# Edge sum of a graph layer: the bias goes into PSUM by ScalarE, and part of the dot product moves to VectorE

## The chip, the cores and the metric

The kernel runs on one core of one Trainium2 chip. The metric is the device time of one execution in microseconds. Engines are named TensorE (PE in the profile; PEld is its weight load), VectorE (DVE), ScalarE (ACT), GpSimd (POOL) and SyncE (SP).

## The reference, cut to what matters

There are 6250 nodes with 512 features and 100,000 edges. Per edge, the features of one end node are projected, combined with a unit vector of the edge and multiplied by a filter that a small network makes from 20 edge features. The products are summed over the edges of a node.

```python
xs = x[:, :C] @ (W_in2f_s / np.sqrt(C))
xv = jnp.einsum('nci,cf->nfi', x[:, C:].reshape(n, C, 3), W_in2f_v) / np.sqrt(C)
sj, vj = xs[idx_j], xv[idx_j]
u = r_ij / jnp.linalg.norm(r_ij, axis=-1, keepdims=True)
Yv = Y1_SCALE * u
o0a = sj * Y0
o0b = jnp.einsum('efi,ei->ef', vj, Yv) / np.sqrt(3.0)   # the dot product, three terms
h = shifted_softplus(f_ij @ Wf1 + bf1)
W = (h @ Wf2 + bf2) * rcut_ij[:, None]                  # the filter, with its bias bf2
m_s = s2 * W[:, :2 * F]
m_v = (v2.reshape(e, 2 * F, 3) * W[:, 2 * F:4 * F, None]).reshape(e, 6 * F)
agg = jax.ops.segment_sum(x_ij, idx_i, num_segments=n)
```

Only 512 columns of the filter are used (four blocks of 128). Behind the sum stand two small projections and a second, dense stage over the nodes, which the change does not touch.

## The kernel before, in words

Three stages follow one another. `prepare` sorts the edges on VectorE, normalises and projects the nodes into a table in device memory, writes the edges' data there too, and lays out the constants. `sum_edges` walks the sorted edges. `finish` is the dense stage.

`sum_edges` works in 196 groups of four tiles of 128 edges. The order on each engine is written out by hand in a function `body(gr)`; semaphores counted by the class `Steps` tie the engines together. With the group of the current body called g:

- GpSimd: `fetch(g+3)` issues four indirect transfers of edge data (`epay`), then `gather(g+2)` issues four indirect transfers of table rows (`got`, 256 KB each). `fetch(g+3)` waits, among others, for `pay_turned` of group g+1.
- TensorE, for t = 0 to 3: `weights(g, t)` makes the filter of a tile in `ps_w`, first the bias (a bf16 matrix of ones times three bf16 parts of the bias, L796) and then the filter proper (fp32, L797); `add_up` sums a tile that is two tiles older (L811, 6 products, each recorded as two matmuls). Between them stand `hidden(g+1)` at t = 0 (L786, into `ps_h`), `turn_pay(g+2)` at t = 1 (L778, into a bank `ps_t` of its own), and `through_w1` at t = 2 of every second group (L827 to L830). The next `weights` waits for VectorE's message of two tiles before, as `ps_w` has two banks.
- ScalarE: `softplus(g+1)` (L725, L727, L729), `copy_pay(g+2)` (L718), `copy_sums` (L747), which `through_w1` waits for, and `turn(g+1)`: all three products of the dot product, 12 instructions of 128x128 (L738), into `vu`.
- VectorE: `messages(g, t)` (L918, L919, L920), and behind them for group g+1 `columns` (L874), `one_hots` (L881), `scale_hots` (L890), `add_softplus` (L898) and, behind the fourth messages, `dots` (L906, L908: two sums of 128x512). In every second group `add_windows` (L934) adds eight sums into `node_sums`.

A group whose body holds `through_w1` is called long below, the other short.

Of the kernel before, what the change touches and what calls it, by code (L numbers as in the profile page):

```python
# [24 lines left out]
BF16 = mybir.dt.bfloat16  # L25
# [8 lines left out]
C = 128  # L34
# [108 lines left out]
def prepare(nc, a, keep):  # L143


    with ExitStack() as ctx:
# [32 lines left out]
        bias_raw = sb("bias_raw", [1, D])  # L179
        bias_left = sb("bias_left", [1, 3, 4, C])  # L180
        bias_part = sb("bias_part", [1, 3, 4, C], BF16)
# [28 lines left out]
        s_bias_part = sem("s_bias_part")  # L210
# [6 lines left out]
        s_win = sem("s_win")  # L217
# [36 lines left out]
        def _(dve):  # L254
# [44 lines left out]
            def squares():  # L299

                dve.wait_ge(s_sq, 1)
                link(nc.vector.tensor_tensor(rsq[:, 0, :], rsq[:, 0, :], rsq[:, 1, :], ALU.add))
                nc.vector.tensor_tensor(rsq[:, 0, :], rsq[:, 0, :], rsq[:, 2, :], ALU.add).then_inc(s_rsq, 1)
                dve.wait_ge(s_bias, 4)
                for n in range(3):
                    link(nc.vector.tensor_copy(bias_part[:, n, :, :], bias_left[:, n, :, :]))
                    if n < 2:
                        link(nc.vector.tensor_tensor(bias_left[:, n + 1, :, :], bias_left[:, n, :, :], bias_part[:, n, :, :], ALU.subtract))
                dve.sem_inc(s_bias_part, 1)
# [16 lines left out]
            nc.vector.memset(keep["ones"][:, :], 1.0).then_inc(s_const, 1)  # L326
# [123 lines left out]
        def _(pool):  # L450
# [11 lines left out]
            for n in range(3):  # L462
                pool.dma_start(keep["bias3"][n:n + 1, :], bias_part[:, n, :, :].rearrange("p b c -> p (b c)")).then_inc(s_win, 16)
# [5 lines left out]
            pool.wait_ge(s_win, 48)  # L469
# [5 lines left out]
        def _(act):  # L475
            act.dma_start(bias_raw[:, :], a["bf2"][:, 0:D]).then_inc(s_bias_raw, 16)
# [10 lines left out]
            for n, first in enumerate(order):  # L487
                nc.scalar.copy(bias_left[:, 0, n, :], bias_raw[:, first:first + 2 * C - 1:2]).then_inc(s_bias, 1)
# [21 lines left out]
            act.wait_ge(s_const, 5)  # L510
# [99 lines left out]
def sum_edges(nc, a, keep):  # L610

    with ExitStack() as ctx:
# [8 lines left out]
        vu = sb("vu", [T, TPG, 3, C])  # L621
# [18 lines left out]
        pay_copied = Steps(sem("pay_copied"), 1)  # L640
# [4 lines left out]
        h_done = Steps(sem("h_done"), 1)  # L645
        w_made = Steps(sem("w_made"), 8)
# [3 lines left out]
        vu_made = Steps(sem("vu_made"), 4)  # L650
        dot_half = Steps(sem("dot_half"), 1)
        dot_made = Steps(sem("dot_made"), 1)
# [12 lines left out]
        def _(pool):  # L665
# [42 lines left out]
        def _(act):  # L708
            vu_made.start(act)
            sum_copied.start(act)  # L710
            pay_copied.start(act)
            with passes(act) as k:
                def copy_pay(gr):
# [4 lines left out]
                    nc.scalar.copy(payT[gr.slot % 2][:, :], ps_t[:, 0:T]).then_inc(pay_copied.sem, 1)  # L718
# [12 lines left out]
                def turn(gr):  # L731
# [19 lines left out]
                softplus(g0)  # L751
                copy_pay(g0.later(1))
                turn(g0)
# [760 lines left out]
```

## Time and profile before

| what | value |
|---|---|
| device time, three runs | 2951.19 us median (2940.08 to 2953.05) |
| the profiled execution, its time | 2954.29 us |
| the profiled execution, its span | 2952.5 us |
| granted clock of TensorE, mean | 0.961 of full speed |
| PE busy | 2637.6 us, 89% of the span |
| DVE busy | 2039.4 us, 69% |
| ACT busy | 1491.3 us, 51% |
| POOL busy | 1548.4 us, 52% |
| DMA | 312.00 MB, mean 106 GB/s |

A share of busy time is a mean over three unlike stages. `sum_edges` takes most of the span: its messages run from 397.9 to 2584.0 us. What an engine's share is within it has to be read from a stretch of that stage alone, and what a busy instruction costs from how far apart two neighbours start, since records of neighbours overlap.

### The profile page before, as it was taken

To read this page: it belongs to the slowest core of one execution; us is meant where nothing else is said; L and a number is where in the kernel's file an instruction comes from. 1 tells how busy PE (TensorE), PEld (TensorE's weight loads), DVE (VectorE), ACT (ScalarE), POOL (GpSimd) and SP (SyncE) were. 2 spreads that over 40 slices of the span, in tenths; PEclk is the share of its full clock that TensorE was granted. 3 is DMA by queue.
4 is the path that set the end of the run, shared out by engine and by line. 5 is a ranking of instruction groups with operands and counts; after the bars stand their busy time and mean duration, and the time that the engine had idled before them with its cause. 6 is when DMAs were issued, how large, how long until landed. Compare 5 with 4: busy or idle time off the path is not lost. (4 is left out here: it accounts for less than half of the span.)

```text
span 2952.5 us, 55326 instructions
## 1 busy us (share of the span) xinstructions
PE 2637.6 (89%) x16557; PEld 2092.0 (71%) x16557; DVE 2039.4 (69%) x5469; ACT 1491.3 (51%) x3964; POOL 1548.4 (52%) x1634
## 2 busy tenths in 40 slices
PE   0136479999999999999999999999999999959998
PEld 0135458888888888888888888888888888846665
DVE  9866346676666667667676666767766766667774
ACT  6524445555555555555555555555555555433332
POOL 0001276666666666666666666766666666400000
PEclk9988779999999999999999999999999999969997
DMA  3564333333333333333333333333333333212221
GB/s 141 233 275 140 122 93 105 98 99 102 96 104 96 100 105 92 105 98 98 103 96 102 98 99 105 93 104 101 95 105 96 101 100 97 74 51 85 83 86 49
DMA packets 122387, 312.00 MB, mean 106 GB/s; under 512 B 29222, under 2 KB 42983, under 8 KB 121694
## 3 DMA queue, kind: packets, MB, share of 16 engines
q0 software_dynamic: 92176, 244.12, 30.4%
q1 hardware_dynamic: 29436, 66.60, 6.4%
q10 hardware_dynamic: 722, 0.66, 0.1%
q8 instruction: 23, 0.38, 0.0%
q14 instruction: 30, 0.25, 0.0%
HBM read 272.79 MB, written 38.45 MB: 105 GB/s over the span
## 5 line engine op out<-in xcount | busy, mean ns | idle before, releaser
L811 PEld LDWEIGHTS ps_sum<-hot,msg 128*128 128x128 f32 x7840 | 1063.3, 192 | 375.0 <-issue 363.3
L811 PE MATMUL ps_sum<-hot,msg 128*128 128x44 f32 (+1 forms) x7840 | 1124.9, 283 | 0.0
L679 POOL DMA_INDIRECT epay<-pay,ids x784 | 740.6, 945 | 443.4 <-issue 245.0
L689 POOL DMA_INDIRECT got<-table,epay x784 | 765.7, 977 | 238.8 <-issue 232.4
L797 PE MATMUL ps_w<-wf,hT 128*128 128x512 f32 x1568 | 803.9, 594 | 0.0
L918 DVE TENSOR_TENSOR msg<-ps_w,got 128x256 f32<-128x256 f32 x784 | 331.5, 423 | 584.5 <-PE ps_w L797 540.3
L738 ACT ACTIVATE vu<-got,epay 128x128 f32<-128x128 f32 x2352 | 708.9, 393 | 10.4 <-DMA got<-table,epay 10.4
L725 ACT ACTIVATE hT<-ps_h 128x512 f32<-128x512 f32 x196 | 117.1, 597 | 906.1 <-PE ps_h L786 906.1
L920 DVE TENSOR_TENSOR msg<-ps_w,got 128x384 f32<-128x384 f32 x784 | 428.0, 546 | 0.0
L797 PEld LDWEIGHTS ps_w<-wf,hT 128*128 128x128 f32 x1568 | 302.5, 193 | 37.0
L796 PE MATMUL ps_w<-bias,ones 128*128 128x512 bf16 x784 | 301.5, 385 | 11.6 <-DVE msg L920 11.6
L811 PE MATMUL ps_sum<-eq,msg 128*128 128x44 f32 x1568 | 246.9, 240 | 0.0
L811 PEld LDWEIGHTS ps_sum<-eq,msg 128*128 128x128 f32 x1568 | 237.7, 190 | 0.0
L786 PE MATMUL ps_h<-payT,wf 128*128 128x128 f32 x1568 | 224.7, 287 | 0.4 <-ACT payT L718 0.4
L919 DVE TENSOR_TENSOR msg<-ps_w,dot 128x128 f32<-128x128 f32 x784 | 219.0, 279 | 0.0
L565 PE MATMUL ps_key<-ident,key 128*128 128x128 f32 x120 | 26.2, 388 | 188.1 <-DVE key L400 150.8
L786 PEld LDWEIGHTS ps_h<-payT,wf 128*128 128x128 f32 x1568 | 192.6, 193 | 1.7 <-issue 1.0
L1231 PE MATMUL ps_l<-h,l 128*128 128x500 f32 x350 | 179.6, 659 | 0.0
L890 DVE TENSOR_TENSOR hot<-eq,epay 128x704 f32<-128x704 f32 x196 | 172.5, 880 | 6.6 <-DMA epay<-pay,ids 6.6
L565 PEld LDWEIGHTS ps_key<-ident,key 128*128 128x128 f32 x120 | 21.0, 203 | 191.9 <-issue 89.3
L1175 ACT ACTIVATE h<-ps_l,b 128x500 f32<-128x500 f32 x75 | 50.8, 677 | 203.7 <-PE ps_l L1231 203.7
L906 DVE TENSOR_TENSOR dot<-vu 128x512 f32<-128x512 f32 x196 | 136.7, 698 | 14.6 <-ACT vu L738 14.6
(179 smaller groups left out, 2874.3 us busy)
## 6 DMA issues: line engine op xcount, KB each, us to landing
x_t<-in_x SPq DMA_DIRECT2D x100, 250.0 KB
node_sums<-in_edges SPq DMA_DIRECT2D x1, 12544.0 KB, 34.7
pay<-node_sums POOLq DMA_DIRECT2D x1, 12544.0 KB, 36.9
epay<-pay,ids POOLq DMA_INDIRECT x784, 2.4
got<-table,epay POOLq DMA_INDIRECT x784
table<-table_rows POOLq DMA_DIRECT2D x50, 250.0 KB, 4.4
x<-in_x SPq DMA_DIRECT2D x25, 500.0 KB
out<-xl SPq DMA_DIRECT2D x25, 500.0 KB
```

Of the source, the lines that this page charges most:

```text
L679: pool.indirect_dma_start(pay[gr.slot][:, t, :], None, a["pay"], bass.IndirectOffsetOnAxis(ap=ids4[gr.slot][:, t:t + 1], axis=0)).then_inc ...
L689: pool.indirect_dma_start(got[gr.slot][:, t, :, :].rearrange("p b c -> p (b c)"), None, a["table"], bass.IndirectOffsetOnAxis(ap=pay[gr.sl ...
L738: last = nc.scalar.activation(vu[:, t, i, :], got[gr.slot][:, t, 1 + i, :], ACT.Copy, scale=pay[gr.slot][:, t, UNIT + i:UNIT + i + 1])
L786: last = nc.tensor.matmul(ps_h[:, t * T:(t + 1) * T], keep["wf1"][:, t, :], payT[gr.slot % 2][:, :], start=True, stop=True)
L796: nc.tensor.matmul(w, keep["ones"][:, :], keep["bias3"][:, :], start=True, stop=False)
L797: nc.tensor.matmul(w, hT[gr.slot % 2][:, t * T:(t + 1) * T], keep["wf2"][:, :, :].rearrange("p b c -> p (b c)"), start=False, stop=True).t ...
L811: last = nc.tensor.matmul(acc[:, cols, :].rearrange("p b w -> p (b w)"), m[:, b, :], hots.rearrange("p b w -> p (b w)"), start=(t == 0 and ...
L890: nc.vector.tensor_tensor(hot[c][:, :, :, :], eq[c][:, :, :].unsqueeze(2).to_broadcast([T, TPG, 4, WIN]), pay[gr.slot][:, :, RCUT:RCUT + 4 ...
L918: nc.vector.tensor_tensor(m[:, 0:2, :], w[:, 0:2, :], x[:, t, 0:1, :].to_broadcast([T, 2, C]), ALU.mult)
L919: nc.vector.tensor_tensor(m[:, 2, :], w[:, 2, :], dot[gr.slot % 2][:, t, :], ALU.mult)
L920: nc.vector.tensor_tensor(m[:, 3:6, :], w[:, 3:4, :].to_broadcast([T, 3, C]), x[:, t, 1:4, :], ALU.mult).then_inc(msg_made.sem, 1)
L1231: last = nc.tensor.matmul(bank(ch, 3 + b)[:, 0:4 * P], l2[:, w, :], h1[:, i, :], start=(n == 0), stop=(n == len(ins) - 1))
```

## The change

TensorE no longer computes the bias. `prepare` loads the bias into all 128 partitions and ScalarE orders it into `keep["bias"]`; the split into three bf16 parts (five VectorE instructions), its three transfers and the matrix of ones are gone. In `sum_edges` ScalarE copies the bias into a bank of `ps_w` ahead of each tile (`seed`), and the filter's matmul adds to it. `ps_w` has four banks, so the bank of `ps_t` is given up: the turned edge data pass through `ps_h`, and `turn_pay` moves from t = 1 to the end of the body and waits for `h_done`. Four matmuls ahead of the loop open the banks. ScalarE makes the first product of the dot product (four instructions), VectorE multiplies and adds the other two (eight instructions), between the first and the second messages. The order on ScalarE is new.

```diff
-            pool.memset(keep["bias3"][:, :], 0.0).then_inc(s_id, 1)
-            pool.wait_ge(s_id, 3)
-            pool.wait_ge(s_bias_part, 1)
-            for n in range(3):
-                pool.dma_start(keep["bias3"][n:n + 1, :], bias_part[:, n, :, :].rearrange("p b c -> p (b c)")).then_inc(s_win, 16)
...
-            act.dma_start(bias_raw[:, :], a["bf2"][:, 0:D]).then_inc(s_bias_raw, 16)
+            act.dma_start(bias_raw[:, :], a["bf2"][:, 0:D].to_broadcast([C, D])).then_inc(s_bias_raw, 16)
...
-        ps_t = ps("ps_t", [C, 512])
-        ps_w = [ps(f"ps_w{t}", [T, 4, C]) for t in range(2)]
+        ps_w = [ps(f"ps_w{t}", [T, 4, C]) for t in range(TPG)]
...
-                    wait(vu_made, gr.it - 4)
+                    wait(dot_made, gr.it - 4)
...
-                def turn(gr):
+                def first_products(gr):
                     act.wait_ge(s_got[gr.slot], gr.use * 64 + 64)
                     act.wait_ge(s_pay[gr.slot], gr.use * 64 + 64)
-                    dot_made.wait(act, gr.it - 1)
+                    msg_made.wait(act, (gr.it - 2) * TPG + 3)
                     for t in range(TPG):
-                        for i in range(3):
-                            last = nc.scalar.activation(vu[:, t, i, :], got[gr.slot][:, t, 1 + i, :], ACT.Copy,
-                                                        scale=pay[gr.slot][:, t, UNIT + i:UNIT + i + 1])
+                        last = nc.scalar.activation(dot[gr.slot % 2][:, t, :], got[gr.slot][:, t, 1, :], ACT.Copy,
+                                                    scale=pay[gr.slot][:, t, UNIT:UNIT + 1])
                     last.then_inc(vu_made.sem, 1)
+                def seed(gr, t):
+                    msg_made.wait(act, gr.it * TPG + t - TPG)
+                    nc.scalar.copy(ps_w[t][:, :, :], keep["bias"][:, :, :]).then_inc(seeded.sem, 1)
...
                 def body(gr):
+                    seed(gr, TPG - 1)
                     if gr.later(1):
+                        first_products(gr.later(1))
                         softplus(gr.later(1))
-                    if gr.later(2):
-                        copy_pay(gr.later(2))
                     if not gr.first:
                         copy_sums(gr)
                     if gr.later(1):
-                        turn(gr.later(1))
+                        for t in range(TPG - 1):
+                            seed(gr.later(1), t)
+                    if gr.later(2):
+                        copy_pay(gr.later(2))
...
-                    pay_copied.wait(pe, gr.it - 1)
-                    nc.tensor.transpose(ps_t[:, 0:T], pay[gr.slot][:, :, :].rearrange("p t r -> p (t r)"),
+                    h_done.wait(pe, gr.it - 1)
+                    nc.tensor.transpose(ps_h[:, 0:T], pay[gr.slot][:, :, :].rearrange("p t r -> p (t r)"),
...
-                    msg_made.wait(pe, gr.it * TPG + t - 2)
-                    w = ps_w[t % 2][:, :, :].rearrange("p b c -> p (b c)")
-                    nc.tensor.matmul(w, keep["ones"][:, :], keep["bias3"][:, :], start=True, stop=False)
-                    nc.tensor.matmul(w, hT[gr.slot % 2][:, t * T:(t + 1) * T],
+                    seeded.wait(pe, gr.it * TPG + t)
+                    nc.tensor.matmul(ps_w[t][:, :, :].rearrange("p b c -> p (b c)"), hT[gr.slot % 2][:, t * T:(t + 1) * T],
                                      keep["wf2"][:, :, :].rearrange("p b c -> p (b c)"),
-                                     start=False, stop=True).then_inc(w_made.sem, 1)
+                                     start=False, stop=True, skip_group_check=True).then_inc(w_made.sem, 1)
...
-                        if t == 1 and gr.later(2):
+                        if t == 3 and gr.later(2):
                             turn_pay(gr.later(2))
...
-                    nc.vector.tensor_tensor(d[:, :, :], vu[:, :, 0, :], vu[:, :, 1, :], ALU.add).then_inc(dot_half.sem, 1)
-                    dot_half.wait(dve, gr.it)
-                    nc.vector.tensor_tensor(d[:, :, :], d[:, :, :], vu[:, :, 2, :], ALU.add).then_inc(dot_made.sem, 1)
+                    for i, made in ((1, dot_half), (2, dot_made)):
+                        for t in range(TPG):
+                            d = dot[gr.slot % 2][:, t, :]
+                            last = nc.vector.scalar_tensor_tensor(out=d, in0=got[gr.slot][:, t, 1 + i, :],
+                                                                  scalar=pay[gr.slot][:, t, UNIT + i:UNIT + i + 1], in1=d,
+                                                                  op0=ALU.mult, op1=ALU.add)
+                        last.then_inc(made.sem, 1)
+                        if i == 1:
+                            dot_half.wait(dve, gr.it)
...
-                        if t < 3 and gr.later(1):
-                            (columns, one_hots, scale_hots)[t](gr.later(1))
-                        if t == 2 and gr.later(1):
-                            add_softplus(gr.later(1))
-                        if t == 3 and gr.later(1):
-                            dots(gr.later(1))
+                        if gr.later(1):
+                            if t == 0:
+                                columns(gr.later(1))
+                                dots(gr.later(1))
+                            else:
+                                (one_hots, add_softplus, scale_hots)[t - 1](gr.later(1))
```

## Rows read from the trace of the kernel before

**Rows 1.** The page's first part: busy time by engine.

```profile
PE 2637.6 (89%) x16557; PEld 2092.0 (71%) x16557; DVE 2039.4 (69%) x5469; ACT 1491.3 (51%) x3964; POOL 1548.4 (52%) x1634
```

**Rows 2.** Busy time by stretch: PE, PEld, DVE, ACT, POOL, clock, DMA share, GB/s.

```profile
1000.00:1500.00 500.00, 500.00 (x3272) 404.10 (x3271) 348.59 (x896) 272.53 (x762) 344.18 (x359) 1.00 0.38 100
```

**Rows 3.** Instructions on the gathered rows: duration min/median/max, first and last start.

```profile
L918 DVE TENSOR_TENSOR msg<-ps_w,got x784: 409/425/426, 397.9 to 2584.0; 128x256 f32<-128x256 f32 x196
```

**Rows 4.** Timeline of the loop, TensorE: start, length.

```profile
1007.38 0.43 PE L827 MATMUL ps_out<-sums,w 128*128 128x88 f32 x2
...
1008.80 0.38 PE L796 MATMUL ps_w<-bias,ones 128*128 128x512 bf16 x1
...
1009.01 1.02 PE L797 MATMUL ps_w<-wf,hT 128*128 128x512 f32 x2
...
1011.13 0.39 PE L796 MATMUL ps_w<-bias,ones 128*128 128x512 bf16 x1
...
1013.47 1.14 PE L786 MATMUL ps_h<-payT,wf 128*128 128x128 f32 x8
...
1016.78 0.31 PE L778 MATMUL ps_t<-ident,epay 128*128 128x128 f32 x1
...
1023.94 1.14 PE L786 MATMUL ps_h<-payT,wf 128*128 128x128 f32 x8
```

**Rows 5.** Timeline of the loop, GpSimd alone, with idle time before it.

```profile
1017.88 0.94 POOL L679 DMA_INDIRECT epay<-pay,ids  x1 [2.13 <-PE ps_t L778]
...
1026.71 0.94 POOL L689 DMA_INDIRECT got<-table,epay  x1 [0.30 <-issue]
1028.35 0.94 POOL L679 DMA_INDIRECT epay<-pay,ids  x1 [0.69 <-issue]
...
1056.93 1.47 POOL L689 DMA_INDIRECT got<-table,epay  x1 [0.30 <-issue]
```

**Rows 6.** Waits over the whole span: total, times, longest.

```profile
DVE msg L918 <- PE ps_w L797: 540.3, 490, 2.1
...
POOL epay L679 <- PE ps_t L778: 192.1, 95, 2.1
```

**Rows 7.** Groups by line and shape: busy us, mean ns.

```profile
L689 POOL DMA_INDIRECT got<-table,epay x784 | 765.7, 977 | 238.8 <-issue 232.4 <-DVE ids L868 5.8 <-DMA epay<-pay,ids 0.6
L679 POOL DMA_INDIRECT epay<-pay,ids x784 | 740.6, 945 | 443.4 <-issue 245.0 <-PE ps_t L778 192.1 <-DVE ids L868 6.0
L727 ACT ACTIVATE hT<-hT 128x512 f32<-128x512 f32 x196 | 123.6, 631 | 6.2
L1349 DVE SCALAR_TENSOR_TENSOR score<-xl,weight 125x128 f32<-125x128 f32 x25 | 7.3, 292 | 0.9
```

**Rows 8.** Timeline of the loop, VectorE and ScalarE.

```profile
1002.86 0.60 ACT L725 ACTIVATE hT<-ps_h 128x512 f32<-128x512 f32 x1 [3.87 <-PE ps_h L786]
...
1004.16 0.72 ACT L729 ACTIVATE hT<-hT,half 128x512 f32<-128x512 f32 x1
...
1005.40 0.46 ACT L747 COPY sums<-ps_sum 128x352 f32<-128x352 f32 x1
...
1014.31 0.28 DVE L919 TENSOR_TENSOR msg<-ps_w,dot 128x128 f32<-128x128 f32 x1
1014.51 0.55 DVE L920 TENSOR_TENSOR msg<-ps_w,got 128x384 f32<-128x384 f32 x1
```

**Rows 9.** Timeline where the loop begins.

```profile
388.93 0.94 POOL L689 DMA_INDIRECT got<-table,epay  x1 [0.30 <-issue]
...
392.55 3.61 ACT L738 ACTIVATE vu<-got,epay 128x128 f32<-128x128 f32 x12 [10.43 <-DMA got<-table,epay]
```

**Rows 10.** Timeline of VectorE around the long gather issue.

```profile
1056.90 0.68 DVE L906 TENSOR_TENSOR dot<-vu 128x512 f32<-128x512 f32 x1
```

**Rows 11.** Timeline of the preparation: VectorE.

```profile
71.53 0.97 DVE L303 TENSOR_TENSOR rsq<-rsq 128x784 f32<-128x784 f32 x1
...
75.30 0.69 DVE L271 TENSOR_TENSOR key<-key 128x512 f32<-128x512 f32 x1
```

More of the change, by code:

```diff
@@ L487, in _ @@
             for n, first in enumerate(order):
-                nc.scalar.copy(bias_left[:, 0, n, :], bias_raw[:, first:first + 2 * C - 1:2]).then_inc(s_bias, 1)
+                nc.scalar.copy(keep["bias"][:, n, :], bias_raw[:, first:first + 2 * C - 1:2]).then_inc(s_bias, 1)
             def add_up(i):
@@ L509, in _ @@
             squared.wait(act, NT - 1)
-            act.wait_ge(s_const, 5)
+            act.wait_ge(s_const, 4)
             nc.scalar.activation(std[:, :], ssq[:, :], ACT.Sqrt, scale=1.0 / D, bias=eps[0:P, 0:1]).then_inc(s_std, 1)
@@ L639, in sum_edges @@
         pay_turned = Steps(sem("pay_turned"), 2)
-        pay_copied = Steps(sem("pay_copied"), 1)
+        pay_copied = Steps(sem("pay_copied"))
         h_made = Steps(sem("h_made"))
@@ L645, in sum_edges @@
         h_done = Steps(sem("h_done"), 1)
+        s_opened = sem("s_opened")
+        seeded = Steps(sem("seeded"))
         w_made = Steps(sem("w_made"), 8)
@@ L649, in sum_edges @@
         hot_made = Steps(sem("hot_made"), 4)
-        vu_made = Steps(sem("vu_made"), 4)
+        vu_made = Steps(sem("vu_made"))
         dot_half = Steps(sem("dot_half"), 1)
-        dot_made = Steps(sem("dot_made"), 1)
+        dot_made = Steps(sem("dot_made"), 4)
         msg_made = Steps(sem("msg_made"), 16)
@@ L708, in _ @@
         def _(act):
-            vu_made.start(act)
             sum_copied.start(act)
-            pay_copied.start(act)
+            act.wait_ge(s_opened, TPG)
             with passes(act) as k:
@@ L717, in copy_pay @@
                         h_made.wait(act, gr.it - 2)
-                    nc.scalar.copy(payT[gr.slot % 2][:, :], ps_t[:, 0:T]).then_inc(pay_copied.sem, 1)
+                    nc.scalar.copy(payT[gr.slot % 2][:, :], ps_h[:, 0:T]).then_inc(pay_copied.sem, 1)
                 def softplus(gr):
@@ L751, in _ @@
                 softplus(g0)
+                for t in range(TPG - 1):
+                    seed(g0, t)
+                first_products(g0)
                 copy_pay(g0.later(1))
-                turn(g0)
                 def body(gr):
+                    seed(gr, TPG - 1)
                     if gr.later(1):
+                        first_products(gr.later(1))
                         softplus(gr.later(1))
-                    if gr.later(2):
-                        copy_pay(gr.later(2))
                     if not gr.first:
@@ L762, in body @@
                     if gr.later(1):
-                        turn(gr.later(1))
+                        for t in range(TPG - 1):
+                            seed(gr.later(1), t)
+                    if gr.later(2):
+                        copy_pay(gr.later(2))
                 over(act, k, NG, 2, body)
@@ L772, in _ @@
             out_made.start(pe)
+            for w in ps_w:
+                nc.tensor.matmul(w[:, :, :].rearrange("p b c -> p (b c)"), keep["ident"][:, :],
+                                 keep["wf2"][:, :, :].rearrange("p b c -> p (b c)"), start=True, stop=True).then_inc(s_opened, 1)
             with passes(pe) as k:
@@ L783, in hidden @@
                     pay_copied.wait(pe, gr.it)
-                    h_done.wait(pe, gr.it - 1)
                     for t in range(TPG):
@@ L901, in dots @@
                 def dots(gr):
-                    d = dot[gr.slot % 2]
                     vu_made.wait(dve, gr.it)
-                    msg_made.wait(dve, (gr.it - 2) * TPG + 3)
-                    nc.vector.tensor_tensor(d[:, :, :], vu[:, :, 0, :], vu[:, :, 1, :], ALU.add).then_inc(dot_half.sem, 1)
-                    dot_half.wait(dve, gr.it)
-                    nc.vector.tensor_tensor(d[:, :, :], d[:, :, :], vu[:, :, 2, :], ALU.add).then_inc(dot_made.sem, 1)
+                    for i, made in ((1, dot_half), (2, dot_made)):
[7 more added lines that the diff above has]
+                            dot_half.wait(dve, gr.it)
                 def messages(gr, t):
@@ L916, in messages @@
                     sum_made.wait(dve, (gr.it - 1) * TPG + t)
-                    m, w, x = msg[t], ps_w[t % 2], got[gr.slot]
+                    m, w, x = msg[t], ps_w[t], got[gr.slot]
                     nc.vector.tensor_tensor(m[:, 0:2, :], w[:, 0:2, :], x[:, t, 0:1, :].to_broadcast([T, 2, C]), ALU.mult)
@@ L1462, in build @@
                 "wf2": sb("wf2", [C, 4, C]),
-                "bias3": sb("bias3", [C, D], BF16),
-                "ones": sb("ones", [C, C], BF16),
+                "bias": sb("bias", [C, 4, C]),
                 "w1": sb("w1", [C, 4, C]),
```

15 lines of the change are left out of this document (1 added, 14 removed).

## The prediction

> **What bounds the kernel now.** The first part of the page [rows 1] shows TensorE the busiest with 89% of the span, but that mean covers three stages. So the second view is busy time by stretch: in a stretch of the loop TensorE is busy for all of its 500 us at full clock, VectorE 349, ScalarE 273, GpSimd 344 [rows 2]. TensorE never pauses there. The length of a group comes from the first and last messages: 2184 us for 783 steps of a quarter group, so 11.17 us a group [rows 3]. The timeline gives the pattern behind it: from one L786 to the next a short group takes 10.47 us [rows 4], so a long one takes about 11.87.
>
> The view of waits says how far the others are from being the bound. VectorE waits 540.3 us for the filter, 2.76 a group, so it has about 8.4 us of work a group. The wait of GpSimd is the row to look at: 192.1 us in 95 waits of about 2.0, one every second group [rows 6]. From one fetch to the next GpSimd takes 1028.35 - 1017.88 = 10.47 us where it did not wait [rows 5]: the idle 0.69 in front of the second is its ordinary pause there. By durations, four of 0.945 and four of 0.977, seven pauses of 0.30 and one of 0.69, it is 10.48 [rows 5, 7]. "Busy" shows 69% because a pause of 0.3 between two issues does not count as busy. GpSimd is 6% from being the bound itself.
>
> **The change part by part.** *The bias matmul.* Two matmuls that follow start 0.21 us apart (1008.80 to 1009.01; [rows 4]), which is what L796 holds TensorE for; its recorded 0.38 overlaps. Its weight load stands in front of it as the fp32 load will stand in front of L797, so I count nothing for it; the bound is the 0.1 us between the two records of such a load and its matmul either way. Four a group: 0.85 us. TensorE's own floor falls from 11.17 to 10.32 (long 11.0, short 9.6). Alone this would be 0.85 x 195 = 166 us.
>
> *The seeds.* Four ScalarE copies of 512 columns. None into PSUM is on record; 512 columns take 0.60 reading PSUM [rows 8] and 0.63 between SBUF tiles [rows 7]. I take 0.6, 2.4 to 2.5 a group. Eight products of 0.29 leave ScalarE (12 take 3.61; [rows 9]): 2.4. ScalarE's load does not change, and it is busy for about half of the stretch, which hides it. It is its order that counts, below.
>
> *Two of three products on VectorE.* Out go L906 and L908, 0.7 each (the first in [rows 10]). In come eight instructions of 128 columns. The nearest row of the operation takes 0.29 (L1349; [rows 7]); the nearest multiply of 128 columns is followed by the next instruction after 0.20 (L919; [rows 8]). So 0.20 to 0.34 each (the upper end adds 0.05 for the scalar read from a tile, my estimate), 1.6 to 2.8 in all; I take 2.4. VectorE's work becomes 8.4 - 1.4 + 2.4 = 9.4 (8.6 to 9.8), under 10.3, with its slack as cover; without cover each 0.1 us costs 20 us. The Trainium skill (VectorE: DVE Perf Modes, the section on the TRN2 errata) says that the latency of SBUF is paid once an instruction and advises tiles of 512 elements or more. By its formula for fp32, (N+151)/0.96 ns, an estimate of eight instructions is 2.3 us against 1.4 for the two; the trace agrees with the formula (L906 0.68 at 512 columns).
>
> *GpSimd.* It issues the same eight transfers a group, and its floor of 10.47 is above TensorE's new 10.32. So at most 0.70 of the 0.85 can be had: 137 us. This is the first place where the gain stops.
>
> *The later `turn_pay`.* `fetch(g+3)` waits for `pay_turned(g+1)`, which moves from the middle of a body to its end and now waits for `h_done` too, and so for the gathered rows: a ring over two groups. Followed for a long group: turn to fetch 1.10 (1016.78 to 1017.88); fetch to the fourth gather 8.83 (to 1026.71) [rows 4, 5]; from its start to rows at hand 3.62 (388.93 to 392.55 [rows 9], the only place where ScalarE waited for them); four products, three steps of 0.295 and one of 0.39, 1.28; softplus 2.02 (1002.86 to 1004.88) and `copy_sums` 0.46 [rows 8]; `through_w1` 1.42 and the last tile 2.33 - 0.21, from the starts 1007.38, 1008.80 and 1011.13 [rows 4]. With 0.1 for a semaphore the sum is 20.95, 10.5 a group. VectorE's way round from the first products (2.4, two messages of 1.0, one-hots 0.34, softplus 0.68, three waits of 0.1: 5.7) is as long as ScalarE's and TensorE's (6.1), so the length of the eight instructions does not decide. The ring equals GpSimd's floor; every us more in the landing costs 0.5 a group, 98 us.
>
> *A port shared by two engines.* One gather issue took 1.47 us where 0.95 is usual; it starts at 1056.93, just behind L906 at 1056.90, whose two inputs are in SBUF, and ends 0.82 behind L906's end [rows 5, 10]. So an issue that starts inside such an instruction waits for its end. The gathers' mean of 0.977 against 0.945 [rows 7] is this, 0.13 a group. Undisturbed, GpSimd needs 10.34. All eight new instructions have two inputs in SBUF. They stand about 5 us behind the fourth gather's start (3.62 + 1.28), last 2.4 and meet two issues, 1.25 apart. If the issue gets in after one short instruction, it waits 0.1 on average: 0.2 a group. `scale_hots` (L890, 0.88, two inputs in SBUF) comes some 4 us later, and I count another 0.2 for it, between 0 and the 0.5 of the one long case. So GpSimd: 10.34 + 0.4 = 10.74, and the ring (20.95 + 0.3) / 2 = 10.6.
>
> *The preparation.* From the end of L303 at 72.50 to the next step of the sort at 75.30 VectorE does nothing but the split of the bias: 2.8 us [rows 11]. The sort's last turn precedes the last ten tiles of the table, so I count 2.8; the bounds are 0 and 2.8. The bias to 128 partitions, the three transfers less and four opening matmuls (below 8 us, while edge data are still awaited) count nothing.
>
> **The sum.** A group goes from 11.17 to 10.74 as GpSimd becomes the bound: 0.43 x 194 = 83 us, and 2.8. The profiled execution took 2954.3: 2954 - 86 = 2868. It lies 3 us above the median of the runs, so I say 2866.
>
> **The rivals.** A measurement of this kernel tells about 0.5%, 15 us, from no change.
>
> 1. *Nothing collides and the ring is hidden.* GpSimd at 10.34 to 10.47: 2951 - (0.70 to 0.83) x 195 - 3 = 2786 to 2812. For it: an issue that starts before VectorE's instruction loses nothing, and the phase may settle so. With TensorE at 10.32 this is also the case of the full gain. Chance 0.15 up to 2812.
>
> 2. *The rows land late.* The ring becomes the bound: landing 0.7 later than at the start of the loop, where nothing else loads the queues, gives 10.85 to 11.0, 2890 to 2920; at 1.4 later, 11.17, nothing is left. Against it: 38% of DMA time [rows 2]. Chance 0.15 for 2900 to 2936, and part of the 0.08 for no change.
>
> 3. *Slower: the issues wait for whole blocks of four.* The eight instructions follow each other without a wait but for one in the middle. If GpSimd gets the port only there and behind the last, each of two issues waits half of 1.2 us: 10.34 + 1.2 + 0.2 = 11.74, 2951 + 0.57 x 195 - 3 = 3059. It decides from the point where all collisions cost 0.83 a group. For it: the long gather waited until L906 had ended. Against it: it got in between L906 and L908, whose gap is small. Chance 0.15, with 2 to 4% slower. The Trainium skill (GPSIMD Engine Reference, Specifications) speaks against the change here: GpSimd's SBUF interface is shared with VectorE, with contention where VectorE's instruction has two SBUF inputs. By that rule, the trace agrees (1.47 against 0.95); it leaves open which of the two prices holds.
>
> 4. *The change does not reach TensorE,* because a seed is late: the seed of the fourth tile waits for the last message of the group before and is wanted some 7 us later. Chance below 0.02.
>
> **How the numbers follow.** Forecast (2812 to 2900) 0.47; rival 1 0.15; 2900 to 2936 0.15; no change 0.08; slower 0.15. Faster is the sum of the first three, 0.77. The range leaves out the lower third of rival 1 and rival 3: 2800 to 2965. The forecast's own range is 2812 to 2900.
>
> **What would show it.** PE's idle time in the loop is no longer nothing: about 0.4 a group, with the wait at `turn_pay`, at `through_w1` or at the first `weights` of a group. GpSimd's wait for the turned data falls far below 192 us, and from fetch to fetch it takes 10.5 to 10.9. The means of L679 and L689 together rise by 0.05 to 0.1 per issue; at 0.15 or more rival 3 is at work, at 0.94 for both rival 1. ScalarE's first products wait for the DMA in most groups. The eight VectorE instructions follow each other after 0.20 to 0.34 us. It is wrong if GpSimd still waits for TensorE in every second group, or if VectorE no longer waits at all: its work would then be above 10 us.

## The result and the profile after

| | before | changed |
|---|---|---|
| median of 4 runs each | 2951.72 us (2940.08 to 2953.05) | 2850.76 us (2844.98 to 2854.81) |
| ratio, with its 95% interval | | 0.9663 (0.964 to 0.9686) |
| a group of the loop, from the starts of the messages | 11.17 us | 10.67 us |
| first message, last message | 397.9, 2584.0 | 397.1, 2485.3 |

The change saves 101 us where the forecast said 86, and the time lies in the forecast's own range. Behind that number stands one wrong step: what holds the new loop is not the engine that the forecast named.

The page of the changed kernel, busy time by engine:

```profile
PE 2510.5 (88%) x15781; PEld 1987.6 (70%) x15781; DVE 2155.9 (76%) x6639; ACT 1465.0 (51%) x3180; POOL 1596.9 (56%) x1630
```

Against [rows 1], TensorE has lost 776 matmuls and 127 us, VectorE has gained 117 us, and ScalarE's load has hardly changed (26 us less). Busy time in the stretch of [rows 2], now with PE, PEld, DVE, ACT, POOL, then clock, DMA share and GB/s:

```profile
1000.00:1500.00 500.00, 491.78 (x3228) 397.41 (x3227) 392.65 (x1214) 276.71 (x607) 372.00 (x374) 1.00 0.39 105
```

TensorE now has gaps: 8.2 us in 500, or 0.175 a group. It no longer fills the whole loop. The instruction whose starts give the length of a group:

```profile
L912 DVE TENSOR_TENSOR msg<-ps_w,got x784: 403/412/426, 397.1 to 2485.3; 128x256 f32<-128x256 f32 x196
```

Worked out as in the prediction from [rows 3]: 2088.2 us over 195.75 groups, 10.67 us each, 0.50 less than before. Times 195.75 that is 98 us of the 101. The waits of the changed kernel, total, times, longest:

```profile
ACT dot L719 <- DMA got<-table,epay: 427.6, 171, 10.4
DVE dot L897 <- ACT dot L719: 419.2, 195, 12.5
...
POOL epay L662 <- PE ps_h L772: 83.4, 91, 1.4
...
PEld ps_out L817 <- ACT sums L733: 37.5, 50, 0.9
```

ScalarE waits for the gathered rows in 171 of 196 groups, where before it did so for 10.4 us in all, at the start. GpSimd still waits for the turned data (L772) in every second group, 91 times; the sum is less than half of what it was [rows 6]. The groups of instructions that are new or whose price was in dispute, busy us and mean ns, then idle time and what ended it:

```profile
L662 POOL DMA_INDIRECT epay<-pay,ids x784 | 786.7, 1003 | 301.8 <-issue 175.0 <-PE ps_h L772 83.4 <-DVE msg L914 37.5
L672 POOL DMA_INDIRECT got<-table,epay x784 | 770.1, 982 | 238.9 <-issue 234.9 <-PE ps_h L772 2.4 <-DVE dot L897 1.2
L787 PE MATMUL ps_w<-wf,hT 128*128 128x512 f32 x1568 | 832.8, 613 | 0.0
L726 ACT COPY ps_w<-bias 128x512 f32<-128x512 f32 x784 | 462.8, 591 | 285.9 <-DVE msg L914 273.0 <-issue 11.0
L897 DVE SCALAR_TENSOR_TENSOR dot<-got,epay,dot 128x128 f32<-128x128 f32 x1568 | 449.8, 348 | 426.1 <-ACT dot L719 419.2
```

Each fetch and gather issue became slower by 58 and 5 ns against [rows 7], a seed takes 0.59 us, and the eight instructions of the two products on VectorE have a recorded mean of 348 ns. The timeline of the changed kernel shows the ring once around. A ring is a chain of waits that comes back to its own start some groups later, here two; the loop can go no faster than once around it in two groups. Start and length, with the idle time before in brackets:

```profile
1003.46 0.31 PE L772 MATMUL ps_h<-ident,epay 128*128 128x128 f32 x1
...
1004.56 1.60 POOL L662 DMA_INDIRECT epay<-pay,ids  x1 [0.88 <-PE ps_h L772]
...
1013.96 1.58 POOL L672 DMA_INDIRECT got<-table,epay  x1 [0.30 <-issue]
...
1018.08 1.28 ACT L719 ACTIVATE dot<-got,epay 128x128 f32<-128x128 f32 x4 [3.54 <-DMA got<-table,epay]
...
1021.16 0.43 ACT L733 COPY sums<-ps_sum 128x352 f32<-128x352 f32 x1
...
1021.64 0.46 PE L817 MATMUL ps_out<-sums,w 128*128 128x88 f32 x2 [0.70 <-ACT sums L733]
...
1025.20 0.31 PE L772 MATMUL ps_h<-ident,epay 128*128 128x128 f32 x1
...
1026.29 0.94 POOL L662 DMA_INDIRECT epay<-pay,ids  x1 [0.73 <-PE ps_h L772]
```

Turn to fetch 1.10, fetch to the fourth gather 9.40, from its start to the rows at hand 4.12, then products, softplus, the copy of the sums and the projection: back at the turn after 21.74 us and two groups. Three links of this chain end a wait of the next engine: GpSimd waits 0.88 for the turn, ScalarE 3.54 for the rows, TensorE 0.70 for the sums. Over the loop GpSimd waits so once in two groups and ScalarE in nearly every group; none has work enough to fill the time. That is what a ring looks like in a profile. This round is a little long: between 450 and 2450 us, the 92 rounds that pass through a projection take 21.35 on average, two groups of 10.67, and consist of 1.10, 9.13, 3.92 and 7.21 us in the same order.

### The profile page after: what moved, and what is told of

Read it like the earlier page. It is cut to its first block and busy times, and to the rows that moved or that the text cites. A ratio compares the mean times of both kernels' runs of the same rounds, so it can differ in the third digit from the quotient of the medians.

```text
span 2849.7 us, 54642 instructions
## 1 busy us (share of the span) xinstructions
PE 2510.5 (88%) x15781; PEld 1987.6 (70%) x15781; DVE 2155.9 (76%) x6639; ACT 1465.0 (51%) x3180; POOL 1596.9 (56%) x1630
## 5 line engine op out<-in xcount | busy, mean ns | idle before, releaser
L662 POOL DMA_INDIRECT epay<-pay,ids x784 | 786.7, 1003 | 301.8 <-issue 175.0
L787 PE MATMUL ps_w<-wf,hT 128*128 128x512 f32 x1568 | 832.8, 613 | 0.0
L897 DVE SCALAR_TENSOR_TENSOR dot<-got,epay,dot 128x128 f32<-128x128 f32 x1568 | 449.8, 348 | 426.1 <-ACT dot L719 419.2
L726 ACT COPY ps_w<-bias 128x512 f32<-128x512 f32 x784 | 462.8, 591 | 285.9 <-DVE msg L914 273.0
L719 ACT ACTIVATE dot<-got,epay 128x128 f32<-128x128 f32 x784 | 250.4, 390 | 472.5 <-DMA got<-table,epay 427.6
L912 DVE TENSOR_TENSOR msg<-ps_w,got 128x256 f32<-128x256 f32 x784 | 324.1, 413 | 8.4 <-PE ps_w L787 7.7
L787 PEld LDWEIGHTS ps_w<-wf,hT 128*128 128x128 f32 x1568 | 250.2, 195 | 7.8 <-issue 1.1
L880 DVE TENSOR_TENSOR hot<-eq,epay 128x704 f32<-128x704 f32 x196 | 175.3, 894 | 6.6 <-DMA epay<-pay,ids 6.6
L700 ACT COPY payT<-ps_h 128x128 f32<-128x128 f32 x196 | 52.1, 266 | 189.9 <-PE ps_h L772 189.9
```

Of the source, the lines that this page charges most:

```text
L662: pool.indirect_dma_start(pay[gr.slot][:, t, :], None, a["pay"], bass.IndirectOffsetOnAxis(ap=ids4[gr.slot][:, t:t + 1], axis=0)).then_inc ...
L719: last = nc.scalar.activation(dot[gr.slot % 2][:, t, :], got[gr.slot][:, t, 1, :], ACT.Copy, scale=pay[gr.slot][:, t, UNIT:UNIT + 1])
L726: nc.scalar.copy(ps_w[t][:, :, :], keep["bias"][:, :, :]).then_inc(seeded.sem, 1)
L787: nc.tensor.matmul(ps_w[t][:, :, :].rearrange("p b c -> p (b c)"), hT[gr.slot % 2][:, t * T:(t + 1) * T], keep["wf2"][:, :, :].rearrange(" ...
L897: last = nc.vector.scalar_tensor_tensor(out=d, in0=got[gr.slot][:, t, 1 + i, :], scalar=pay[gr.slot][:, t, UNIT + i:UNIT + i + 1], in1=d, ...
L912: nc.vector.tensor_tensor(m[:, 0:2, :], w[:, 0:2, :], x[:, t, 0:1, :].to_broadcast([T, 2, C]), ALU.mult)
```

## The experiments

The question was which of three limits holds the new loop: GpSimd's own pass of four fetches and four gathers, the ring over two groups, or VectorE. All ratios are to the kernel before, with 95% intervals; lengths of a group come from the first and last message of each trace. The kernel before was measured again beside each set, with medians from 2951 to 2953 us, so times of different sets can be compared. Line numbers differ a little between kernels.

### Opening the ring

The fetch of a group waits for a turn four groups back instead of two.

```diff
-        pay_turned = Steps(sem("pay_turned"), 2)
+        pay_turned = Steps(sem("pay_turned"), 4)
...
-                    wait(pay_turned, gr.it - 2)
+                    wait(pay_turned, gr.it - 4)
```

> The changed kernel, but the fetch of edge data waits for the turn of the group four before it instead of two before it, which opens the ring over two groups. Theory A (the ring through the late turn sets the pace, the changed kernel's 10.67 us a group being half of it): GpSimd no longer waits for the turn, its time from fetch to fetch is 9.95 us of pure issue plus 0.4 of collisions with VectorE, and the pace falls to TensorE's, 10.3 to 10.5 us: 30 to 65 us less than the changed kernel, 2785 to 2820. Theory B (GpSimd itself is the bound, 10.34 to 10.74, as the prediction had it): no change, 2845 to 2855. Theory C (TensorE is the bound already): no change, and TensorE's idle time stays at 0.18 us a group.

Measured: 2808.81 us (2803.12 to 2815.61), ratio 0.9532 (0.9505 to 0.9558), 42 us below the changed kernel. The same stretch of this kernel:

```profile
1000.00:1500.00 500.00, 500.00 (x3313) 405.35 (x3312) 408.24 (x1247) 286.96 (x624) 372.78 (x385) 1.00 0.40 107
```

TensorE is busy for all of it again, and a group takes 10.42 us. All the work of GpSimd is still there, eight issues a group, and it fits into 10.42: so GpSimd at 10.74 was not the bound. Two of its rows bear on how the prediction came to its number:

```profile
1005.90 0.95 POOL L672 DMA_INDIRECT got<-table,epay  x1 [0.30 <-issue]
1007.15 0.94 POOL L662 DMA_INDIRECT epay<-pay,ids  x1 [0.30 <-issue]
```

The pause between the last gather and the next fetch, which the prediction took as 0.69, is 0.30 here, like all others. Over the loop this one pause is 0.30 to 1.14, with a median of 0.30 and a mean of 0.48, so GpSimd even has time to wait.

The same edit on the kernel before tells whether that alone would have been worth something:

> The kernel before with the early fetch alone. TensorE is busy for 500 of 500 us there and GpSimd waits on it, so all theories say the same as the kernel before within 0.5%, 2940 to 2965: the wait for the turn only holds back what is ahead anyway. A gain of over 0.5% would say that the early fetch itself, and not the change, is worth something.

Measured: 2952.27 us (2941.84 to 2955.72), ratio 1.0001 (0.9986 to 1.0017), a group 11.16 us. Before the change TensorE's own work is the bound, and the wait for the turn, though GpSimd waits in it, costs nothing.

### Lengthening the ring

Two copies that nobody reads stand between the landing of the rows and the first products. ScalarE has room for them by its load; they only lengthen the chain.

```diff
                     act.wait_ge(s_pay[gr.slot], gr.use * 64 + 64)
+                    for n in range(2):
+                        extra = nc.scalar.copy(spare[:, :], got[gr.slot][:, n, :, :].rearrange("p b c -> p (b c)"))
+                        extra.then_inc(s_spare, 1)
+                        act.wait_ge(s_spare, gr.it * 2 + n + 1)
                     msg_made.wait(act, (gr.it - 2) * TPG + 3)
```

> The changed kernel with two idle ScalarE copies of 128x512 (0.6 us each, 1.2 to 1.3 with their waits) between the landing of the gathered rows and the first products. Theory A (a ring over two groups through the late turn sets the pace): half of it shows, 0.6 to 0.65 us a group, 10.67 to 11.3; 118 to 128 us more than the changed kernel, 2965 to 2980. Theory B (GpSimd or TensorE is the bound): ScalarE has 4.7 us of spare time a group, nothing changes, 2845 to 2860.

Measured: 3075.56 us (3069.47 to 3083.02), ratio 1.0423 (1.0388 to 1.0457); a group takes 11.83 us. The expected range was 2965 to 2980. And with the ring opened by the edit above:

> The same two idle copies in the kernel with the early fetch. The ring over two groups is open there, TensorE is busy for 500 of 500 us at 10.42 a group. Theory A: ScalarE has spare time and nothing behind it is late, so 2800 to 2820, as without the copies; the difference to the run above is then the price of the wait alone. If another ring over one group (copies, products, softplus, hidden layer) is nearly as long, it is 2820 to 2900.

Measured: 2807.42 us (2805.49 to 2808.88), ratio 0.9518 (0.9491 to 0.9544), 10.42 us a group. ScalarE's busy time with the ring open rises from 287.0 to 343.9 us in 500, or 1.2 a group. So 1.2 us more on ScalarE cost 225 us in the ring and nothing outside it. This is the plainest evidence that the ring is the bound of the changed kernel. Its price was twice what the ring's length explains, though: 1.16 us a group instead of 0.6. The rest comes with TensorE's clock. The stretches of the kernel with the longer ring, closed (PE, PEld, DVE, ACT, POOL, clock):

```profile
980.00:990.00 10.00, 9.18 (x64) 7.43 (x62) 5.11 (x16) 5.07 (x12) 7.61 (x8) 1.00 0.40 111
990.00:1000.00 10.00, 8.99 (x27) 6.52 (x27) 6.50 (x19) 4.18 (x9) 3.80 (x4) 0.53 0.37 105
1000.00:1010.00 10.00, 10.00 (x66) 8.20 (x65) 8.31 (x25) 6.19 (x14) 6.72 (x8) 0.96 0.35 90
```

and the timeline of its TensorE:

```profile
991.01 0.73 PE L823 MATMUL ps_out<-sums,w 128*128 128x88 f32 x2 [1.83 <-ACT sums L739]
...
993.78 1.91 PE L793 MATMUL ps_w<-wf,hT 128*128 128x512 f32 x2
```

TensorE stood idle for 1.83 us, and behind that it ran for about 10 us with a granted clock of 0.53, near the lower of its two levels (1.2 GHz of 2.4): 27 matmuls where 64 went before, and 1.91 us for a pair that takes 1.02 at full clock. Busy looks high in such a stretch, because a slow matmul counts as busy. All 84 rounds through a projection between 450 and 2450 us bear it out: from the first products to the turn, 33 with the clock at 1.00 take 7.14 us, where the changed kernel has 7.21, and 51 in which it fell take 8.98. With 1.10, 9.13 and 5.23 us for the other parts (the two copies are in the last), a round at full clock is 22.6 us, the 11.3 a group that was expected.

### The seeds without the products

ScalarE makes all three products, as before, beside the seeds; VectorE makes the two sums.

```diff
-                    msg_made.wait(act, (gr.it - 2) * TPG + 3)
+                    dot_made.wait(act, gr.it - 1)
                     for t in range(TPG):
-                        last = nc.scalar.activation(dot[gr.slot % 2][:, t, :], ...
+                        for i in range(3):
+                            last = nc.scalar.activation(vu[:, t, i, :], ...
...
-                    for i, made in ((1, dot_half), (2, dot_made)):
-                        ... eight scalar_tensor_tensor ...
+                    nc.vector.tensor_tensor(d[:, :, :], vu[:, :, 0, :], vu[:, :, 1, :], ALU.add)
+                    nc.vector.tensor_tensor(d[:, :, :], d[:, :, :], vu[:, :, 2, :], ALU.add)
```

> The changed kernel, but ScalarE makes all three products of the dot product again (12 instructions, 3.6 us) and VectorE only adds (two of 512 columns). Theory A (the ring decides): 3.6 instead of 1.28 us on ScalarE's and TensorE's way round, which no longer waits for VectorE's products: the ring grows by 2.3 us, 1.15 a group, to 11.8 us; 225 us more than the changed kernel, 3050 to 3090, slower than the kernel before. Theory B (GpSimd is the bound, the ring has slack): fewer collisions, 10.4 to 10.7, 2800 to 2855.

Measured: 3255.82 us (3243.75 to 3262.14), ratio 1.1033 (1.0994 to 1.1072), 12.70 us a group. The direction was expected, the size (3050 to 3090) not. The stretch, and the waits:

```profile
1000.00:1500.00 500.00, 447.48 (x2714) 357.43 (x2712) 294.94 (x779) 318.79 (x821) 322.69 (x315) 0.93 0.33 87
```

```profile
POOL epay L663 <- PE ps_h L774: 453.6, 102, 6.9
...
PEld ps_out L819 <- ACT sums L735: 268.8, 97, 3.4
```

ScalarE is busy for 319 of 500 us, far from full, yet its order puts twelve products instead of four ahead of the softplus and the copy of the sums, and TensorE waits up to 3.4 us for the sums; the clock falls too, to 0.93 on average. How much of the 405 us over the changed kernel each of the two makes was not separated. With the ring open:

> Seeds alone (ScalarE makes all three products) with the early fetch, so with the ring over two groups open. Theory A (ScalarE's 3.6 us of products cost only because they stand in that ring; its load is 9.3 us a group against TensorE's 10.42): 2800 to 2835, the moved products are worth nothing once the ring is open. Theory D (ScalarE's load with its waits is a bound of its own, or a ring over one group through products, softplus and the hidden layer): 2850 to 2950.

Measured: 2808.78 us (2804.72 to 2813.59), ratio 0.9517 (0.9489 to 0.9545), 10.42 us a group. The same edit goes from 3256 to 2809. With the ring closed, moving two products to VectorE is worth 405 us; with it open, nothing that shows.

### The products without the seeds

The kernel before, with its bias matmul and its early turn, and the first product on ScalarE, two on VectorE at the old place behind the messages.

```diff
 # in the kernel before, in place of the three products and two sums
+                        last = nc.scalar.activation(dot[gr.slot % 2][:, t, :], got[gr.slot][:, t, 1, :], ACT.Copy, ...
...
+                            last = nc.vector.scalar_tensor_tensor(out=d, in0=got[gr.slot][:, t, 1 + i, :], ...
```

> The kernel before with the products alone moved: ScalarE makes the first, VectorE the other two in the place where it added before; TensorE still computes the bias. TensorE keeps its 11.17 us a group, and VectorE's work rises by 0.9 us against 2.8 of slack. All theories: the same as the kernel before within 0.5%, 2940 to 2965. If it is slower by 1% or more, collisions on the shared port or VectorE's chain of messages cost more than the slack shows.

Measured: 2952.76 us (2941.8 to 2955.14), ratio 1.0003 (0.9987 to 1.002), 11.15 us a group. The eight instructions, collisions and all, are hidden behind TensorE's 11.17.

### The two ways through the ring

From the rows at hand back to the turn, the prediction counted 5.7 us by VectorE and 6.1 by ScalarE and TensorE, which in long groups pass through the projection. If they are that close, shortening one alone gives little. One kernel leaves the eight instructions out (its dot product is the first product alone):

```diff
-                    for i, made in ((1, dot_half), (2, dot_made)):
-                        ... eight scalar_tensor_tensor ...
+                    dve.sem_inc(dot_made.sem, 1)
```

> The changed kernel without VectorE's eight instructions: the dot product keeps its first term only. It measures what the eight cost where they stand. Theory A (the ring through ScalarE's softplus, the copy of the sums and TensorE's projection decides in long groups, VectorE's way in short ones): the collisions of these eight leave GpSimd's pass, and VectorE's way is 2.3 us shorter; 10.4 to 10.55 us a group, 25 to 50 us less than the changed kernel, 2800 to 2825. Theory B (GpSimd with its collisions is the bound): the mean issue falls from 0.99 to 0.96, 0.2 to 0.3 a group, 40 to 60 us less. If nothing changes, the eight instructions cost nothing and TensorE is the bound.

Measured: 2841.72 us (2840.95 to 2847.9), ratio 0.9641 (0.9615 to 0.9668), 10.60 us a group. That is 9 us less than the changed kernel where 25 to 50 were expected, and the two intervals overlap. The same with the ring open:

> The early fetch, and VectorE's eight instructions left out (the dot product keeps its first term only). TensorE has no idle time with the early fetch, so without VectorE's products nothing is gained: 2800 to 2820. The mean issue of GpSimd says what the eight cost it: 0.974 with them; without them 0.95 to 0.96 if the collisions are theirs, 0.97 if they are those of the scaled one-hots.

Measured: 2805.05 us (2798.97 to 2806.27), ratio 0.9513 (0.9487 to 0.954), 10.42 us a group. The other kernel shortens ScalarE's and TensorE's way: the projection goes behind the last tile's sums, right ahead of the turn, so that TensorE reaches it later and doesn't wait for the copied sums.

```diff
-                        if t == 2 and gr.slot % 2 == 0 and not gr.first:
+                        if t == 3 and gr.slot % 2 == 0 and not gr.first:
                             through_w1(gr)
```

> The changed kernel, but in long groups the projection stands behind the last tile's sum and ahead of the turn, not between the third and the fourth tile. Theory A with ScalarE's and TensorE's way deciding in long groups (softplus, copy of the sums, projection, last tile, turn): the last tile no longer waits behind the projection, TensorE's wait for the copied sums (0.35 us a group) goes, and the pace falls to 10.45 to 10.6 us, 2810 to 2840. If VectorE's way (products, two messages, one-hots, softplus) decides, or GpSimd, nothing changes: 2845 to 2855.

Measured: 2841.56 us (2835.46 to 2844.76), ratio 0.9628 (0.9603 to 0.9654), 10.60 us a group; 2810 to 2840 was expected, and again the interval overlaps that of the changed kernel. Both together:

> The late projection, and VectorE's eight instructions left out (the dot product keeps its first term only): both ways through the ring are shorter. Theory A: the ring falls below TensorE's 10.42 us a group, 2800 to 2815, as with the early fetch. If GpSimd's own issue with its collisions were the bound, it stays where one product alone was, 2835 to 2850.

Measured: 2805.46 us (2802.12 to 2815.28), ratio 0.9513 (0.9482 to 0.9544), 10.44 us a group.

| us | eight instructions in | left out |
|---|---|---|
| projection in its place | 2851 | 2842 |
| projection late | 2842 | 2805 |

About 9 us for each alone, which is hardly clear of the noise, and 45 for both, which is: two ways of nearly equal length lie side by side, and the ring is as long as the longer of them. With both shortened the ring has fallen to about TensorE's own time. A stretch of the last kernel:

```profile
500.00:2400.00 1900.00, 1900.00 (x12550) 1536.34 (x12549) 1161.03 (x3274) 1047.53 (x2364) 1434.48 (x1456) 1.00 0.40 107
```

The fastest that computes everything is the changed kernel with its fetch opened to four groups back (the two others with an open ring and all products are as fast): 2809 us, 1.5% below the changed kernel and 4.7% below the kernel before by its ratio of 0.9532. None of the kernels tried went below TensorE's 10.42 a group.

## Why the prediction came out, and the step that failed

- **TensorE's floor, forecast 10.32.** Measured 10.42, as TensorE is busy for 500 of 500 us with the ring open. Of the 0.85 that the bias matmuls held, 0.1 did not come back. With the ring open, three tiles of eight have their pair of matmuls at 1.10 us instead of 1.02. They are tiles in which the pair stands directly behind the sums of an older tile:

```profile
999.35 1.10 PE L787 MATMUL ps_w<-wf,hT 128*128 128x512 f32 x2
...
1001.55 1.11 PE L787 MATMUL ps_w<-wf,hT 128*128 128x512 f32 x2
```

  Three times 0.08 over two groups is 0.12 a group, about the size missed. So "I count nothing for it" was slightly short, if it is the fp32 weight load, now without a bias matmul ahead of it, that shows there; no run tested this.
- **The seeds, 0.6 each.** 591 ns. ScalarE's load stayed, as put. The Trainium skill (ScalarE: Activation LUTs, What ACT_TABLE_LOAD costs) gives 186 ns plus 0.833 ns an element for an instruction with immediate operands, so 613 ns for 512 columns as an estimate; the trace has 4% less. The same page (Step-by-step: what each stage is for) holds PSUM to be the nearer port of ScalarE; 591 into PSUM against 631 between SBUF tiles [rows 7] agrees with it, though these are different operations.
- **The eight instructions, 2.4.** A run of eight takes 2.34 us, 0.29 each. The estimate that the prediction made by the Trainium skill (VectorE: DVE Perf Modes, the section on the TRN2 errata) was 2.3.
- **GpSimd as the bound, "so GpSimd: 10.34 + 0.4 = 10.74".** This is the step that failed, and it failed in the reading of [rows 5]: "the idle 0.69 in front of the second is its ordinary pause there". That fetch starts at 1028.35, and the turn that it waits for is this row of the kernel before:

```profile
1027.25 0.31 PE L778 MATMUL ps_t<-ident,epay 128*128 128x128 f32 x1
```

  It starts 1.10 ahead, as in the long group, where 1016.78 to 1017.88 is 1.10 too. From 450 to 2450 us every one of the 179 fetches stands 1.10 behind a turn: GpSimd waited for TensorE in every group, not in every second one, and the 0.69 held 0.39 of waiting. The 10.47 was thus TensorE's pace and not GpSimd's floor. GpSimd's own pass is 8 x (0.944 + 0.305) = 9.99 us. With all collisions of the changed kernel it is 4 x (1.003 + 0.982) + 8 x 0.305 = 10.38, under the 10.67 of the changed kernel and just under TensorE's 10.42. In the opened and lengthened kernel GpSimd waits for nothing but its issues, and its pass of 4 x (1.035 + 0.960) + 2.44 = 10.42 is as long as the group: neither engine has slack there. That TensorE alone is enough to hold 10.42 is seen where GpSimd has less to do: with the eight instructions left out and the ring open its pass is 4 x (0.949 + 0.963) + 2.44 = 10.09, and a group still takes 10.42. The rows of the opened and lengthened kernel, in which every pause is 0.30 to 0.31:

```profile
L664 POOL DMA_INDIRECT epay<-pay,ids x784 | 811.8, 1035 | 244.4 <-issue 237.2 <-DVE ids L864 6.6 <-DMA epay<-pay,ids 0.6
L674 POOL DMA_INDIRECT got<-table,epay x784 | 752.7, 960 | 239.0 <-issue 208.8 <-DMA epay<-pay,ids 30.2
```

- **The ring, (20.95 + 0.3) / 2 = 10.6.** Worked out rightly, and put second. Measured 10.67. Part by part, the 92 rounds have 1.10 for 1.10, 9.13 for 8.83 and 0.3 of collisions, 3.92 for 3.62 (the landing), and 7.21 for the 7.40 from the rows at hand to the turn: 0.3 too little and 0.2 too much. The experiments show it as the bound three times: opened, it gives 42 us; lengthened by 1.2 us, it costs 225; opened and lengthened, nothing. The forecast time came out by luck: GpSimd's wrong 10.74 and the ring's true 10.67 lie 0.07 apart. The second rival, the ring as the bound, thus has the right mechanism with too high a price: it asked for rows that land 0.7 later and a group of 10.85 to 11.0; they land 0.3 later on average, and with GpSimd's pass at 10.38 the ring leads even at the length first put, 10.6. The first rival, a hidden ring and the full gain, is what the opened ring gives: 2809, at the upper end of its 2786 to 2812.
- **"The length of the eight instructions does not decide."** Right, and for the reason given: 5.7 against 6.1. Taking them out gave 9 us, and 36 once the other way was short too.
- **Collisions, 0.2 + 0.2 = 0.4 a group.** The sum is 4 x (1.003 + 0.982 - 2 x 0.944) = 0.39. The parts are not. In the trace from 500 to 2400 us, some 178 groups, 174 issues start inside `scale_hots` (L880) and take 1.287 on average, 0.33 a group; 314 start inside the run of eight (L897) and take 0.974, 0.05 a group. Of the 174, the 120 that start 0.06 to 0.67 us behind the start of L880 take 1.43 on average, and all of them end 0.81 to 0.85 behind its end: they wait for it. Nearly all that start within 0.04 us of its start (45 of 47) take the usual 0.94 to 0.95. An issue that starts inside the run gets in almost at once:

```profile
1004.46 0.88 DVE L880 TENSOR_TENSOR hot<-eq,epay 128x704 f32<-128x704 f32 x1
```

```profile
1007.73 2.34 DVE L897 SCALAR_TENSOR_TENSOR dot<-got,epay,dot 128x128 f32<-128x128 f32 x8 [1.19 <-ACT dot L719]
...
1008.96 0.94 POOL L662 DMA_INDIRECT epay<-pay,ids  x1 [0.30 <-issue]
```

  The fetch at 1004.56 in the ring above lies in the first and takes 1.60; the one at 1008.96 lies in the second and takes 0.94. So the third rival, issues that wait for whole blocks of four, is out. Of the rule of the Trainium skill (GPSIMD Engine Reference, Specifications) that contention comes with VectorE's instructions of two SBUF inputs, the trace agrees for the long one (1.287 on average, 0.94 otherwise) and hardly for the short ones (0.974).
- **The preparation, 2.8.** Not had. At its very start VectorE now waits 1.78 us for the load of the edges' sources, which it did not do before. That load takes 5.5 us to land, before 3.5; the bias, now 256 KB instead of 2, is loaded at the same time. So the sort goes on behind the place of the split at 74.24 instead of 75.30 [rows 11], 1.1 earlier, and the next wait for a transfer ends at 153.01, where it ended at 153.40 before:

```profile
6.32 1.23 DVE L337 SCALAR_TENSOR_TENSOR key<-src,eid 128x1024 int32<-128x1024 int32 x1 [1.78 <-DMA src<-in_src]
...
74.24 0.69 DVE L267 TENSOR_TENSOR key<-key 128x512 f32<-128x512 f32 x1
...
153.01 4.17 DVE L311 TENSOR_TENSOR node_sums<-rvec,rnorm 128x784 f32<-128x784 f32 x3 [6.95 <-DMA node_sums<-in_edges]
```

  The first message starts 0.8 us earlier than before, which is no more than the spread: three traces of kernels with the old preparation have it at 396.1 to 397.9. The first wait is there in other kernels with the new preparation (1.90 and 1.81 us in two of them) and in none of those three; that the wider load of the bias causes it was not tested.
- **The sum.** Loop 98 us for the forecast 83, start 0.8 for 2.8. Behind the last message the profiled execution takes 364.4 us, before it was 368.5; nothing there was changed, and the other traces have 360.0 to 368.2, whatever the kernel. So these 4 us are spread, and not a gain.
- **What was to be seen in the profile.** ScalarE's wait in most groups and GpSimd's smaller wait were there. But the prediction also said that it is wrong "if GpSimd still waits for TensorE in every second group", and GpSimd does: 91 waits for L772 in 196 groups. By its own sign the account of GpSimd as the bound had failed, whatever the time said. TensorE's idle time was forecast at 0.4 a group and is 0.175, as its floor was 0.1 higher and the group 0.07 shorter than put; the remaining 0.07 is not accounted for. The mean over both kinds of issue rose by 0.03, from 0.961 to 0.993, not by 0.05 to 0.1: the kernel before already had 0.13 us of collisions a group, and the changed one has 0.39.

One figure in the prediction is a slip without effect: the 2184 us between the first and the last messages are 2186.1 in [rows 3], and give its 11.17. Open stays why the rows land 0.3 later than at the start of the loop.

## What to carry to other kernels

When a busy engine is relieved, the next bound need not be an engine: follow every wait that reaches back over a fixed number of iterations and add up the chain, and let it compete with the busy times of the engines. Before a pause is taken as "ordinary" and put into an engine's floor, compare it with the other pauses of the same engine (here 0.30), and look whether its end stands at a fixed distance from another engine's work. If a ring turns out to be near the bound, ask first how many iterations back its wait reaches: here changing a 2 to a 4 gave 42 us and made the move of two products to VectorE irrelevant.

## What the runs showed of the hardware

- A gap in TensorE's work can cost more than itself. Behind 1.83 us of idling the granted clock was 0.53 for some 10 us; over 500 to 2400 us of the kernel with the longer ring the mean was 0.95, and its group grew by 1.16 us where the chain had grown by 1.2 in two groups. Not every gap did this: in 51 rounds waits for the sums of 1.04 to 2.07 us at this place were followed by a fall, and in 33 rounds waits of up to 2.08 us were not. In the changed kernel, whose waits at the same place are at most 0.9 us, the clock stayed at 1.00.
- A run of eight VectorE instructions with two SBUF inputs costs the GpSimd issues that start in it 0.03 us each, while one such instruction of 0.88 us costs them 0.34 on average: an issue that starts 0.06 to 0.67 us behind its start ends 0.81 to 0.85 behind its end. In this case what counts for the neighbour is the length of one instruction, not the sum.
- TensorE adds onto what ScalarE has written into a PSUM bank, without a start of its own accumulation, for a copy of 0.59 us a tile. This kernel opens each bank once by a matmul, 6.7 us for all four; they end 15 us before the first edge data arrive. No run left the opening out.
